# The attention product issued between the two halves of the next scores

## The diff under test

`attend(n)` and the wait for v that stands before it move into a helper, which is called between `scores(n + 1, 0)` and `scores(n + 1, 1)`. In the last step, which has no next scores, the call stays where it was. No instruction of any engine is added or taken away but for the order on TensorE.

```diff
@@
             project_v(job(-1, "v0b"), 0, 1, 0)
+
+            def attend_now(b, gq, n):
+
+                if gq == 0:
+                    pe.wait_ge(m_free, job(b - 1, "v0b") + 1)
+                if gq == 2:
+                    pe.wait_ge(m_free, job(b, "v1b") + 1)
+                attend(n)
 
             def body(b, gq, p, n, first, last):
@@
                 if more:
                     scores(n + 1, 0)
+                    attend_now(b, gq, n)
                     scores(n + 1, 1)
                 else:
                     pe.wait_ge(ol_done, n)
@@
                     x_in_tile(1, 1)
-                if gq == 0:
-                    pe.wait_ge(m_free, job(b - 1, "v0b") + 1)
-                if gq == 2:
-                    pe.wait_ge(m_free, job(b, "v1b") + 1)
-                attend(n)
+                if not more:
+                    attend_now(b, gq, n)
```

## The program it belongs to

```python
# layer 1, 16 heads of 64; q, k, v from three projections
scores = einsum('bqhd,bkhd->bhqk', q * SCALE, k)      # 256 x 256 for each head
attn   = softmax(scores, axis=-1)
out    = einsum('bhqk,bkhd->bqhd', attn, v)           # the attention product
x      = x + (out @ w_out + b_out) * tanh(gate)
# layer 2, each row by one of 4 experts
e      = argmax(layernorm(x) @ Wr + br)
x      = x + relu(layernorm(x) @ We1[e] + be1[e]) @ We2[e] + be2[e]
```

## Where the time went without the edit

| | us |
|---|---|
| median of 3 runs | 550.13 (547.66 to 550.37) |
| the profiled execution, its own time | 548.55 |
| its span, first to last instruction | 546.6 |
| TensorE matmuls busy | 516.8 (95%), 4202 instructions |
| TensorE weight loads | 453.2 (83%) |
| VectorE busy | 365.2 (67%) |
| ScalarE busy | 305.4 (56%) |
| GpSimd busy | 220.5 (40%) |
| mean granted TensorE clock | 0.995 of full speed |

### Profiler output for the unedited kernel

One profiled execution on the slowest core, in us unless ns is written; L12 is line 12 of the kernel. 1 busy time (PEld: TensorE's weight loads), 2 busy tenths in 40 slices (PEclk: granted clock), 3 DMA queues, 4 the chain that ended last, 5 costly groups with the idle time before them and its releaser, 6 DMA issues. The chain is left out here.

```text
span 546.6 us, 11753 instructions
## 1 busy us (share of the span) xinstructions
PE 516.8 (95%) x4202; PEld 453.2 (83%) x4202; DVE 365.2 (67%) x885; ACT 305.4 (56%) x868; POOL 220.5 (40%) x265
## 2 busy tenths in 40 slices
PE   2899999999999999999999999999987989999995
PEld 2678898898889888888988898887876878899994
DVE  3977657656775776677587667679798675555552
ACT  4777767566766666675676767579771211122210
POOL 1263454343454344445434544467412432222221
PEclk9999999999999999999999999999998999999999
DMA  8700053000000000000000000041900511111100
GB/s 270 239 23 1 0 185 144 1 21 1 2 21 20 2 21 21 1 1 21 20 2 21 1 2 2 30 156 60 344 22 21 175 43 38 40 40 42 40 21 7
DMA packets 20614, 29.00 MB, mean 53 GB/s; under 512 B 2383, under 2 KB 17104, under 8 KB 20432
## 3 DMA queue, kind: packets, MB, share of 16 engines
q1 hardware_dynamic: 17792, 19.86, 11.6%
q10 hardware_dynamic: 1088, 4.19, 2.0%
q0 software_dynamic: 1680, 4.22, 2.0%
HBM read 22.06 MB, written 6.60 MB: 52 GB/s over the span
## 5 line engine op out<-in xcount | busy, mean ns | idle before, releaser
L563 POOL TENSOR_TENSOR p_sb<-p_sb,inv_sum 128x512 f32<-128x512 f32 x128 | 132.9, 1052 | 155.4 <-DVE inv_sum L909 155.4
L683 ACT ACTIVATE p_sb<-bank,neg_max 128x256 f32<-128x256 f32 x256 | 118.8, 478 | 35.2 <-DVE neg_max L903 35.2
L691 ACT ACTIVATE pt_sb<-bank 128x512 f32<-128x512 f32 x128 | 70.4, 607 | 56.1 <-PE bank L1346 56.0
L903 DVE TENSOR_REDUCE neg_max<-bank 128x2 f32<-128x512 f32 x128 | 81.3, 678 | 8.2 <-PE bank L1332 8.1
L898 DVE TENSOR_TENSOR qk_lo_sb<-bank,qk_hi_sb 128x512 fp32r<-128x512 f32 x64 | 44.1, 688 | 53.9 <-ACT qk_hi_sb L678 53.9
L802 ACT ACTIVATE h1t_hi<-bank 128x512 fp32r<-128x512 f32 x38 | 20.7, 595 | 101.8 <-PE bank L1513 101.8
L1346 PE MATMUL bank<-ident,p_sb 128*128 128x128 f32 x512 | 67.7, 274 | 4.1 <-POOL p_sb L563 3.0
L1346 PEld LDWEIGHTS bank<-ident,p_sb 128*128 128x128 f32 x512 | 58.5, 143 | 8.1 <-POOL p_sb L563 5.3
L1359 PE MATMUL bank<-pt_sb,v_sb 128*64 128x256 f32 x512 | 62.3, 385 | 0.0
L683 ACT ACTIVATION_READ_ACCUMULATOR p_sb<-bank,neg_max 128x1 f32 x256 | 54.0, 211 | 0.0
L624 POOL DMA_INDIRECT out_x<-y_sb,idx x19 | 19.2, 1008 | 85.2 <-DVE y_sb L1197 80.6
(11 more groups left out here) (175 smaller groups left out, 1363.9 us busy)
## 6 DMA issues: line engine op xcount, KB each, us to landing
w_lo<-in_we ACTq DMA_DIRECT2D x4, 1024.0 KB, 9.4
w_lo<-in_we SPq DMA_DIRECT2D x4, 1024.0 KB, 9.8
xg<-expert_rows SPq DMA_DIRECT2D x19, 129.5 KB, 2.1
c_in<-in_ctx SPq DMA_DIRECT2D x8, 256.0 KB, 2.7
expert_rows<-xn SPq DMA_DIRECT2D x5, 388.5 KB, 3.9
x_all<-in_x SPq DMA_DIRECT2D x1, 1792.0 KB, 10.8
w_lo<-in_w_kv SPq DMA_DIRECT2D x3, 512.0 KB, 6.8
x_all<-in_be SPq DMA_DIRECT2D x1, 1536.0 KB, 7.9
```

Of the source, the lines that this page charges most:

```text
L563: g.tensor_tensor(pv, pv, rs, ALU.mult).then_inc(norm_done, 1)
L683: last = a.activation(p_sb[:, (h * TB + t) * S:(h * TB + t + 1) * S], s_ps[h][:, t * S:(t + 1) * S], ACT.Exp, bias=neg_max[:, h * TB + t:h ...
L691: a.activation(pt_sb[:, h * TB * S:(h + 1) * TB * S], t_ps[h % 2][:, :], ACT.Copy).then_inc(pt_done, 1)
L903: v.tensor_reduce(neg_max[:, h * TB:(h + 1) * TB], s_ps[h][:, :].rearrange("p (t k) -> p t k", t=TB), AX.X, ALU.max, negate=True).then_inc ...
```

## Expected

TensorE, busy for all of 285.00 us between 60 and 345 us, was taken to bound the attention steps. 550.1 + 3.1 (31 steps) + 2.0 (two steps) = 555.2, forecast as 555.0 us, 550 to 561 in 8 of 10 cases.

## Timing with the edit

The kernel now needs 1.8% more time.

The changed kernel takes 558.81 us (median, 558.2 to 560.77), against 549.4 us for the kernel before in the same comparison. The ratio is 1.0181, with a 95% interval of 1.0142 to 1.0219: 9.4 us slower.

A forecast was written before the change was run, and what follows sets the result against it.

The forecast's parts named there:

- TensorE bounds the attention steps: Attention steps, 60 to 345 us: TensorE busy for all of 285.00 us, so the change gains only where TensorE waits.
- The copies are just in time: Product after the first scores half: last copy ends at 239.72, product could start at 239.87, 0.15 us to spare.
- 0.1 us a step: Every attention step on TensorE: estimate for the semaphore and the extra switch from scores to projection; 31 steps make 3.1 us.
- The rest of VectorE's queue slides by about 1.1 us: VectorE, behind the later second scores half: out_low's end goes from 243.90 to about 244.95.
- A normal step covers this: Normal attention step: the next transpose starts at 245.40, after out_low's later end near 244.95, so no loss.
- Two steps whose transposes already waited for `o_lo` pay 1 us each: At 35.53 and 389.35 us, transposes have no slack: about 1 us lost each, 2 us in all.

## Review

### Why the prediction was right in direction and missed the main cause

The time was forecast at 555 us, in a range of 550 to 561, and measured at 558.81, against 549.4 for the kernel before: a loss of 9.4 us where 5.1 had been added up. That it fell into the range owes something to luck, since a term that did not come stood against a larger one that was missing. The main cause of the loss is that the later scores hold up VectorE's reading of the product, and the output projection, in the first step of seven batches, needs it at once. The ruler is the same 24 steps in each kernel, from the product of step 3 to that of step 27, which lost 8.52 us. Letting that projection wait only before its last two head pairs gave back 4.30 of them, and brought the ratio from 1.0181 to 1.0076. The second cause is one more change of work on TensorE in each step: with the projection's wait moved so and the product's wait for the copied heads split in two, 3.50 us stayed, with TensorE busy all the time.

- **TensorE bounds the attention steps, so the change can lose but hardly gain.** Right: 24 steps that had taken 283.20 us, all of them busy, took 291.72.
- **The copies are just in time, and 0.1 us a step covers the semaphore and the extra change from scores to projection (3.1 us in 31 steps).** The mechanism was right and the size too small. The further change of work alone costs 0.146 us a step, about 4.5 us in 31 steps by that rate. The copies cost 0.11 us more in one step of four, 0.69 us in 24 steps, found by letting the product wait for the third and the fourth copy apart. In the last batch the product waited three times, 1.6 us in idle time; the split alone gave nothing back there, and 0.49 us together with the late wait of the projection. The trace of the kernel before had already shown starts 0.21 us apart from scores to product and 0.22 behind the first projection matmul, where 0.12 is the distance within one kind of work; I counted the gap before the product, which was there in any case, and put a round number on the new one.
- **The rest of VectorE's queue slides by about 1.1 us.** Right in kind: VectorE waits 1.48 us for the scores of head 2. In the step that the prediction was read from, `o_lo` had ended 4.94 us after the start of the scores and now ended 5.81 us after it, 0.87 later. For the product of a batch's last step, which the output projection reads, it is 0.86 later (4.94 to 5.80), and for that of the second step not at all (5.83 in both).
- **A normal step covers this, since the next transpose, the first reader of the bank, starts later.** This is the step that failed. I took the transpose for the first that waits for `o_lo`, from a step that has no output projection. In the first step of a batch the projection, which runs ahead of the transpose, waits for `o_lo` in the code, and there was next to no slack for it: at the start of batch 5 it began 0.10 us after `o_lo` had ended. It cost 0.72 us in each batch, about 5.0 us in seven by that rate, and none of it was in the sum.
- **Two steps whose transposes already waited for `o_lo` pay 1 us each.** Wrong: counted from the start of their scores, those transposes begin 0.05 and 0.14 us later than before, and `o_lo` ends 0.06 and 0.00 us later. In the first of the two VectorE was held by other work: its maxima began 1.99 us after the scores in the kernel before, which is probably why the later scores moved little there.

With 2 us that did not come and about 7 us that were missing (5.0 for the projection, 1.4 for the changes of work, 0.8 for the copies at 0.11 in seven steps), the sum goes from 5.1 to 10.3 us. From the product of step 0 to that of step 31 the traces show 10.43 us (363.51 before, 373.94 after), the medians 9.4. The parts add up within the 24 steps, too: 4.30, 0.69 and 3.50 us make 8.49 of the 8.52 lost.

The other way out of the wait, moving VectorE's reading of the product ahead of the maxima of heads 2 and 3, made it worse: 571.18 us, against 558.81 with the order alone, since the late maxima then held up the next projections for 10.0 us.

### What to carry to other kernels

When an order on one engine is changed, list every wait on each semaphore that becomes late, in every kind of step, not only the one in the step on the screen: here the first reader in program order was the one that paid. An engine that the profile shows as busy all the time need not be at its limit; look at the distances between starts, for the added change between scores and projection cost 3.50 us in 24 steps, all of it booked as busy. And here a late product was better met by moving the wait to the part of the consumer that needs it: that gave 4.3 us back in 24 steps, where letting VectorE read the product sooner, ahead of other work, lost about 12 more in the whole kernel.

### What the runs showed of the hardware

A change between matmuls of different tile shapes on TensorE is not free here, and shows in no idle time. Within the scores (which start in pairs), or within a projection, starts lie 0.12 us apart. From the last scores (64 x 128 tiles) to the first projection (128 x 128) it was 0.20 us, both in the same type, and 0.23 behind the first matmul. Changes of work that stay at 128 x 128 show no such gap: in the kernel before, from the projection of q and k to that of the output it is 0.12 us (220.63 to 220.75), and to the transposes, which are in another type, 0.12 as well (214.19 to 214.31). From the last transpose on to the second projection matmul it is 0.23 us for two starts (212.76 to 212.99). With two more changes between scores and product in each of 31 steps of the kernel before, and the product's wait split in two, the time went from 548.21 to 558.42 us. The Trainium skill, TensorEngine Tiling (Array Packing), Key Properties, states that changing the tiling mode drains TensorE. The traces agree in that every change of tile shape in the 24 steps has such a gap and the changes within one shape named above have none; no run changes the tile shape alone, and none shows the drain itself.

Busy time of matmuls is no measure of work: the same 2,495 matmuls or so of 24 steps read as 283.20, 286.70 and 290.67 us, each time 100% of the window. The Trainium skill, Perfetto Trace Analysis, Identifying the Most-Contended Engine, says that matmul busy share is not a good measure of the distance to the limit; these three windows agree.
